# The end of a fused Mamba, RNN and expert kernel: the last expert placed behind the steps of the recurrence

## What was changed

The order of TensorE's work at the end is rewritten. The h2b pass of chunk 6 goes into the last unit, and so do the loads of xi (chunks 0 to 6), of the last chunk's operands and of the expert's weights. GpSimd multiplies and adds the last chunk's residual operands ahead (its output becomes x1 * g + x, to which out * g is added). The output product's first three of four terms come before the last sums of states. The second layernorm goes by quarters, two of them on ScalarE and two on VectorE. The last chunk's wi result is written straight to the recurrence's buffer in SBUF. Its expert is cut into 32 pieces, one behind each of the first 32 steps of the recurrence, with the sums of the expert held in PA over all eight hidden blocks. Its gelu is 0.5 x (1 + tanh(...)) from VectorE and a plain ScalarE tanh, and its silu goes the same way, so no table is loaded. The recurrence's input is copied by VectorE into PSUM two steps ahead in place of an identity product. x2, g2 and out are laid out so that a DMA piece has 4 KB in place of 1 KB, and the final stage has eight buffers for the output and three PSUM areas.

```diff
@@ slot_jobs, head is None
-                + [(("h1", post, m), 2, 44) for m in range(4, 8)])
+                + [(("h1", post, m), 2, 44) for m in range(4, 8)] + [(("h2b", post, h), 6, 50) for h in range(2)])
...
+LAST_HALF = 34
+RNN_STEPS = SEGL - 1 + VERIFY
+def ffn_piece(n):
+    kind, i = divmod(n, 8)
+    return (("h1", 0), ("h2", 0), ("h1", 4), ("h2", 4))[kind] + divmod(i, 2) if kind < 4 else None
+def h1_step(m):
+    return 16 * (m // 4) + 2 * (m % 4) + 1
...
         def by_step(x, c):
-            return x[c * TC:(c + 1) * TC, :].rearrange("(k t j) d -> j k t d", t=NT, j=SEGL // NT)
+            return x[c * TC:(c + 1) * TC, :].rearrange("(k j t) d -> j k (t d)", t=NT, j=SEGL // NT)
...
@@ SyncE, in the last unit
+                if s == NU - 1:
+                    yield end(s, ("wi", post, 1), 9)
+                    load_post(post + 1)
+                    load_post_x(post + 1)
+                    for c in range(NCH - 1):
+                        load_xi(c)
...
@@ TensorE, after the last unit
+            for h in range(2):
+                bank = open_job(("out", unit, h))
+                for j in range(2):
+                    for k in range(ET - 1):
+                        pe.matmul(bank[:, j * DM:(j + 1) * DM], cols(zs[:, k, :], 2 * h + j), woutT[:, k, :],
+                                  start=(j == 0 and k == 0), stop=False, skip_group_check=True)
             for j in range(4):
                 sum_states(ET * NU - 1, j)
...
+            def expert(n):
+                if ffn_piece(n) is None:
+                    return
+                kind, first, i, half = ffn_piece(n)
+                k = first + i
+                name = ("h1", last, k)
+                if kind == "h1":
...
+                    mm = pe.matmul(job_psum(name), w1[:, half, i * P:(i + 1) * P], xT[:, half, :], start=(half == 0), stop=(half == 1))
...
+                else:
...
+                    pe.wait_ge(ge_ok, k + 1)
+                    for j in range(2):
+                        t = 2 * half + j
+                        mm = pe.matmul(PA[:, half, j * DM:(j + 1) * DM], cols(hid[:, i, :], t), w2[:, i, :],
+                                       start=(k == 0 and j == 0), stop=(k == MH - 1), skip_group_check=True)
...
+            for n in range(RNN_STEPS):
...
-                    pe.matmul(rnn_bank(n, m), ident[:], xi[:, :, m, j, :], start=True, stop=False)
+                    pe.wait_ge(pre_ok, n - 1)
...
                 mm.then_inc(rnn_sum, 1)
+                expert(n)
...
@@ VectorE, beside the steps
+            def load_sums(n):
+                j = n + 1 if n < SEGL - 1 else n - (SEGL - 1)
+                dve.wait_ge(rnn_tanh, n)
+                dve.tensor_copy(UX[:, n % 2, 0:DT * NSEG].rearrange("p (m c k) -> p m c k", m=DT, k=SPC), state(xi, j)).then_inc(pre_ok, 1)
...
+            steps = {h1_step(m): m for m in range(MH)}
+            for n in range(RNN_STEPS):
+                if 2 <= n + 2 < RNN_STEPS:
+                    load_sums(n + 2)
+                if n - 1 in steps:
+                    gelu_take(steps[n - 1])
+                    gelu_square(steps[n - 1])
+                if n - 2 in steps:
+                    gelu_cube(steps[n - 2])
+                if n - 4 in steps:
+                    gelu_end(steps[n - 4])
...
@@ GpSimd, in the last unit
+                    if s == NU - 1 and p == 26:
...
+                        pool.tensor_tensor(p1[:], p1[:], p2[:], ALU.mult).then_inc(q_mul, 1)
+                    if s == NU - 1 and p == 28:
...
+                        pool.tensor_tensor(p1[:], p1[:], p3[:], ALU.add).then_inc(q_ok, 1)
...
@@ VectorE, the final stage
-                F = (PD, UX)[c % 2]
+                F = (PD[:], UX[:], PA[:, 0:2])[c % 3]
                 dve.wait_ge(fin_tr, c + 1)
-                if c >= 3:
-                    dve.wait_ge(stored[c % 3], 16 * (c // 3))
```

More of the change, by code:

```diff
@@ L154 @@
             + [("cv", 0, m) for m in range(ET)] + [("dbc", 0)] + [("dl", 0, m) for m in range(2)])
[L155 to L158, removed]
+EPILOGUE = ([("out", NU - 1, h) for h in range(2)] + [("tr2", NCH - 1, d) for d in range(DT)]
+            + [("wi", NCH - 1, m) for m in range(DT)] + [("h1", NCH - 1, m) for m in range(MH)])
 ORDER = PROLOGUE + [name for s in range(NU) for name, _, _ in slot_jobs(s)] + EPILOGUE
@@ L238 @@
             if (name[0] == "f2" and name[1] not in (1, 2) or name[0] in ("h2a", "h2b")) and name[2] == 0]
+GELU_SCALE, GELU_CUBE = 0.7978845608028654, 0.044715
+LAST_HALF = 34
+W2_ALL = sum(n for _, n in W2_LOADS)
+RNN_STEPS = SEGL - 1 + VERIFY
[4 more added lines that the diff above has]
+    return 16 * (m // 4) + 2 * (m % 4) + 1
 def layer_loads(unit):
@@ L286, in build @@
         gather = sb(top, "gather", [P, CH])
-        winx = sb(top, "winx", [P, DT, ED])
         winz = sb(top, "winz", [P, DT, ED])
@@ L349, in build, with flat @@
             g2a = sb(st, "g2a", [P, NCH, NT, DM])
-            fin = sb(st, "fin", [P, 3, NT, DM])
+        def flat(x):
+            return x.rearrange("p t d -> p (t d)")
+        fin = [flat(t[:]) for t in (p1, p2, p3, gb)] + [flat(t[:, 2 * h:2 * h + 2, :]) for t in (zs, hid) for h in range(2)]
         PD = psum("PD", [P, BANKS, TC])
@@ L482, in load_h2 @@
             def load_h2(c, half):
-                job_ready(sp, w2_before(c, half))
+                if c == NCH - 1 and half:
+                    sp.wait_ge(h2_done, 4)
+                else:
+                    job_ready(sp, w2_before(c, half))
                 sp.dma_start(w2[:], a["h2w"][c, half]).then_inc(w2_in, 16)
@@ L559, in store_xi, with load_xi, load_back @@
                 sp.dma_start(xi_d[c], xi_st).then_inc(xi_out, 16)
+            def load_xi(c):
+                if c == 0:
+                    job_ready(sp, ("x", NU - 1, ET - 1))
+                    for m in (ET - 2, ET - 1):
+                        job_ready(sp, ("cv", NU - 1, m))
+                        job_ready(sp, ("z", NU - 1, m))
+                    wait(sp, "raw", NU)
+                    wait(sp, "ms_ok", NT * NCH)
+                    sp.wait_ge(x1_out, 16 * NCH)
+                    sp.wait_ge(xi_out, 16 * (NCH - 1))
+                    sp.dma_start(whT[:], a["whT"]).then_inc(rnn_in, 16)
+                sp.dma_start(xi[:, c].rearrange("p m t j k -> p m (t j k)"), xi_d[c]).then_inc(rnn_in, 16)
+            def load_back(dst, src, c):
+                sp.dma_start(flat(dst[:, c]), by_step(src, c)).then_inc(back_in, 16)
             def next_x(s):
@@ L630, in beside @@
                     store_g(chunk(head))
+                if s == NU - 1:
+                    yield end(s, ("h1", post, 7), 1)
+                    load_h1(post + 1, 0)
+                    yield end(s, ("h2b", post, 1), 1)
+                    load_h2(post + 1, 0)
                 if late is not None:
@@ L666, in _ @@
                         load_c(s + 1, h)
-                if post_chunk(s + 1) is not None:
+                if s + 1 < NU and post_chunk(s + 1) is not None:
                     load_post(post_chunk(s + 1))
             last = NCH - 1
-            load_h1(last, 0)
-            load_h2(last, 0)
-            load_post_x(last)
+            store_g2(last - 1)
+            wait(sp, "mul", NP * NU)
+            wait(sp, "keep", NP * NU)
+            wait(sp, "gate", ET * NU)
+            sp.wait_ge(x2_out, 16 * last)
@@ L673, in _ @@
+            for c in range(4):
+                load_back(x2a, x2_d, c)
             store_x2(last)
-            store_xi(last)
+            for c in range(4, last):
+                load_back(x2a, x2_d, c)
             load_h1(last, 1)
-            load_h2(last, 1)
[L677 to L683, removed]
@@ L684, in _ @@
-            store_g2(last)
-            sp.wait_ge(g2_out, 16 * NCH)
[L686 to L691, removed]
+            sp.wait_ge(g2_out, 16 * last)
@@ L692, in _ @@
+            for c in range(4):
+                load_back(g2a, g2_d, c)
+            sp.wait_ge(x2_out, 16 * NCH)
+            load_back(x2a, x2_d, last)
+            load_h2(last, 1)
+            for c in range(4, last):
+                load_back(g2a, g2_d, c)
+            sp.wait_ge(last_g2, 2)
+            sp.dma_start(rows(g2_d[last * TC:NCH * TC, :]), gb[:]).then_inc(g2_out, 16)
+            sp.wait_ge(g2_out, 16 * NCH)
+            load_back(g2a, g2_d, last)
             for c in range(NCH):
@@ L693, in _ @@
                 sp.wait_ge(fin_ok, c + 1)
-                sp.dma_start(by_step(out[0], c), fin[:, c % 3]).then_inc(stored[c % 3], 16)
-            for b in range(3):
-                sp.wait_ge(stored[b], 16 * len(range(b, NCH, 3)))
+                sp.dma_start(by_step(out[0], c), fin[c]).then_inc(stored, 16)
+            sp.wait_ge(stored, 16 * NCH)
         @block.tensor
@@ L861, in _ @@
                 upto(NG)
+            last, unit = NCH - 1, NU - 1
+            wait(pe, "gate", ET * NU - 1)
+            pe.wait_ge(wout_in, 16 * layer_loads(unit))
+            for h in range(2):
```

(182 more changed lines are left out.)

125 lines of the change are left out of this document (76 added, 49 removed).

## The computation

```python
xn = layernorm(x)
s = two_mamba_layers(xn)                 # ED 512, 16 states, conv of 4, associative scan over 4096 tokens
g = silu(expert(xn, relu))               # 256 -> 512 -> 256
x = x + s * g
xn = layernorm(x)
# RNN over 4096 tokens:
#   xi = xn @ Wi.T + bi ; h = tanh(xi[t] + h @ Wh.T + bh)
s = rnn(xn)
# eight experts of 1024 hidden, each for its own 512 consecutive tokens
g = silu(gelu_tanh(xn @ W1[c] + b1[c]) @ W2[c] + b2[c])
out = x + s * g
```

## The kernel as it stood

| what | us |
|---|---|
| time, median of 3 runs | 2359.45 (2356.3 to 2359.93) |
| the profiled execution's own time | 2358.18 |
| its span | 2356.1 |
| VectorE busy | 1944.9 (83%) |
| TensorE matmul busy | 1889.4 (80%) |
| GpSimd busy | 1498.9 (64%) |
| ScalarE busy | 1430.6 (61%) |
| granted TensorE clock, mean, as a share of full | 0.906 |

### Its profile

One profiled execution on the slowest core, in us unless ns is written; L12 is line 12 of the kernel. 1 busy time (PEld: TensorE's weight loads), 2 busy tenths in 40 slices (PEclk: granted clock), 3 DMA queues, 4 the chain that ended last, 5 costly groups with the idle time before them and its releaser, 6 DMA issues. The chain is left out here.

```text
span 2356.1 us, 25077 instructions
## 1 busy us (share of the span) xinstructions
PE 1889.4 (80%) x6774; PEld 918.4 (39%) x6774; DVE 1944.9 (83%) x1887; ACT 1430.6 (61%) x2169; POOL 1498.9 (64%) x1188
## 2 busy tenths in 40 slices
PE   5796869788977989788978989788978986676596
PEld 2343234334433444334433444334433442233385
DVE  0899999989988899889988999889988999992003
ACT  3666657667675776567675776577675866563221
POOL 0677677768776677668776777668776777771000
PEclk9898879899998999899988999899989998797797
DMA  3223233424342323424243322423242322321252
GB/s 122 65 72 102 76 89 81 135 59 138 83 141 81 101 69 108 140 74 127 82 138 84 108 81 86 150 75 115 83 155 57 88 66 60 109 82 47 85 160 72
DMA packets 117031, 226.52 MB, mean 96 GB/s; under 512 B 10318, under 2 KB 42830, under 8 KB 115100
## 3 DMA queue, kind: packets, MB, share of 16 engines
q1 hardware_dynamic: 116892, 224.92, 32.7%
HBM read 131.55 MB, written 26.21 MB: 67 GB/s over the span
## 5 line engine op out<-in xcount | busy, mean ns | idle before, releaser
L1231 DVE TENSOR_TENSOR_SCAN ring<-PA,carry,bx 128x512 f32<-128x512 f32 x1024 | 1256.9, 1266 | 83.9 <-ACT PA L1140 76.1
L1421 POOL TENSOR_TENSOR ring<-ring,crep 128x1024 f32<-128x1024 f32 x512 | 1208.0, 2359 | 40.9
L1140 ACT ACTIVATE PA<-dx,acol 128x512 f32<-128x512 f32 x1024 | 690.1, 686 | 522.2 <-DVE ring L1231 484.0
L1219 DVE TENSOR_TENSOR bx<-UX,brep 128x1024 f32<-128x1024 f32 x512 | 615.7, 1204 | 93.4 <-PE UX L820 71.5
L1418 POOL COPY carry<-ring 128x2 f32<-128x2 f32 x512 | 108.8, 213 | 454.3 <-DVE ring L1231 451.7
L820 PE MATMUL UX<-u,sel 128*128 128x512 f32 x512 | 283.1, 637 | 54.2 <-POOL u L1409 38.4
L832 PE MATMUL PY<-ring,gather 128*32 128x512 f32 x2048 | 270.3, 650 | 68.9 <-POOL ring L1421 68.9
L727 PE MATMUL PD<-xc,cdiag 128*128 128x512 f32 x512 | 258.7, 637 | 41.4 <-ACT xc L1050 32.1
L727 PE MATMUL PD<-xT,w 128*128 128x512 f32 x384 | 180.5, 604 | 18.9 <-ACT gb L1094 10.9
L738 PE MATMUL PD<-w,hid 128*128 128x256 f32 x768 | 191.8, 387 | 0.0
L727 PEld LDWEIGHTS PD<-xc,cdiag 128*128 128x128 f32 x512 | 102.0, 204 | 184.3 <-issue 184.3
(11 more groups left out here) (109 smaller groups left out, 1650.2 us busy)
## 6 DMA issues: line engine op xcount, KB each, us to landing
dx<-delta SPq DMA_DIRECT2D x256, 256.0 KB, 4.2
brep<-bc_d SPq DMA_DIRECT2D x64, 256.0 KB, 3.8
crep<-bc_d SPq DMA_DIRECT2D x64, 256.0 KB, 3.4
cdiag<-in_cdiag SPq DMA_DIRECT2D x14, 1024.0 KB, 6.0
p<-in_L_attn_x SPq DMA_DIRECT2D x16, 512.0 KB, 5.0
w<-in_h1w SPq DMA_DIRECT2D x16, 512.0 KB, 4.6
w<-in_h2w SPq DMA_DIRECT2D x16, 512.0 KB, 4.1
winx<-in_winT SPq DMA_DIRECT2D x14, 512.0 KB, 4.7
```

The lines of the kernel that those rows point to most:

```text
L1140: act.activation(PA[:, g % 3, :], dx[:, k % 3, :], ACT.Exp, scale=acol[:, layer(s), i:i + 1]).then_inc(S["a_ok"], 1)
L1219: dve.tensor_tensor(bx[:, pair % 3], UX[:, k % 2, :].unsqueeze(1).broadcast_to([P, 2, TC]), brep[:, h:h + 2, :], ALU.mult).then_inc(S["bx_ ...
L1231: dve.tensor_tensor_scan(ring[:, g % RING, :], PA[:, g % 3, :], bx[:, g // 2 % 3, g % 2, :], carry[:, layer(s), i:i + 1], ALU.mult, ALU.ad ...
L1421: pool.tensor_tensor(ring[:, g:g + 2, :], ring[:, g:g + 2, :], crep[:, h:h + 2, :], ALU.mult).then_inc(S["mul"], 1)
```

## A guess before measuring

The kernel stays nearly as it is until the scans end; one dependent chain (normalisation and expert, recurrence, output) sets the last 225 us. Sum: 89 less 7, plus 9, less 4, is 87 us less, about 2272 us, range 2260 to 2292.

## Measured

Change in run time: -3.5%.

The changed kernel takes 2276.48 us (median of 4 runs, 2273.94 to 2279.78) against 2359.69 us before in the same runs. The ratio is 0.9647, with a 95% interval of 0.9635 to 0.9658: 83.2 us less. The whole difference lies behind the last unit's start: there the two traces are still some 0.3 us apart (a scan starts at 1999.62 us before and at 1999.31 us after). In the table the gate is VectorE's multiplication of the last summed states (zs<-PY), and the wi product named further on is the one that makes the recurrence's input, xn @ Wi.T.

A forecast was written before the change was run, and what follows sets the result against it.

The forecast's parts named there:

- The first term: Between the last gate and the recurrence's first product: 17 to 20 us stay of 107.8, so about 89 us go.
- The recurrence: Steps with a piece of the expert: 0.15 to 0.3 us more each, 5 to 9 us given back over 32 steps.
- VectorE's gelu: In the recurrence's steps: up to 1.9 us of VectorE work in a step, which may add some time.
- taking the identity products out saves almost nothing: In the recurrence: its loop goes through the tanh and the identity products fit in between, so removing them gains almost nothing.
- The last unit: In the scans' last unit: the h2b pass and two GpSimd operations cost up to 5 us, 4 in the sum.
- The end: Final stage: eight buffers let the multiply-add pairs run through in 20 us, last store shorter; 8 to 10 us less.
- The mis-sized term: At the kernel's end: the last store was to be shorter, within the 8 to 10 us less there.

## Looking back

### Why the prediction was right, and where it was not

The forecast was 2272 us, 87 us less, from a sum of four terms: 89 us less between the last gate (VectorE's multiplication behind the last scan) and the recurrence, 7 us more in the recurrence, 9 us less at the end, and 4 us more in the last unit of the scans. Measured were 2276.48 us, 83.2 us less. The first term carried the forecast and came true; two of the three small ones were off by more than half their size.

**The main cause: the last chunk's expert and the loads of xi left the chain between the last gate and the recurrence.** I forecast 89 us less from the last gate's multiplication to the recurrence's first product, and the traces show 89.6 us (107.8 against 18.2 us), in three parts. Up to GpSimd's root of the variance the stretch fell from 21.2 to 6.6 us. An h2b pass (the second half of the second product of the expert of the chunk before), which kept TensorE until 8.6 us after the gate, no longer stands before the output product, and three of that product's four terms now run ahead of the gate: what stays of it behind the gate took 1.99 us in place of 7.07. From the root to the first wi product, which makes the recurrence's input, the normalisation in quarters brought 6.1 down to 4.9 us. From the first wi product to the first step it fell from 80.6 to 6.8 us. That is 73.8 us: 14.6 us of it were the issue and the landing of the xi loads (2227.16 to 2241.71), and 59.3 us the expert and its stores.

Two runs size the parts. With the same 32 pieces of the expert put in a row before the recurrence the kernel took 2306.78 us, 30.3 us more, and the recurrence started 30.5 us later after the gate. With xi loaded only when the last wi product was done it started 13.7 us later, and the kernel took 2290.28 us. The other 28.8 us of the expert (59.3 less 30.5) are what its old form took beyond the new one in a row; this is a difference of two traces, as no run changed the form alone. Between 2161 and 2222 us the old chain ran with a mean granted clock of 0.76 to 0.82, where that of the new form in a row was 0.85 and then 1.00, it held three table loads of 1.28 us, each gelu waited for a whole half, and its output buffer waited 5.6 us for a store (2190.17 to 2195.73). How these share the 28.8 us was not measured apart. By the Trainium skill (TensorE: Matmul & The Clock Gate, Part 1: The HAM clock gate) the array's clock is throttled by default and activity releases it; the traces agree, with 0.98 and 1.00 in the recurrence before and after, and 0.76 to 0.82 in the old chain with its waits.

**The recurrence: forecast 7 us longer, measured 4.8.** I estimated 0.15 to 0.3 us more in each of the 32 steps with a piece of the expert. It was 0.125 us (1.755 against 1.63 us), 4.0 us in all: the eight recurrent records take 0.89 us of TensorE's time and the piece 0.86, and the tanh is hidden behind the piece. VectorE's gelu held no step up. A second weight load that landed 15.4 us after its issue made one step 2.58 us long, 0.8 us more than the others, and the plain steps add 0.9 us. About 1 us comes back at the start: before, the first products ran at a granted clock of 0.50 behind TensorE's wait for xi, and the first two tanhs lay 2.99 us apart, against 1.68 us after.

**A sentence that fell: that taking the identity products out saves almost nothing.** In the kernel before, an identity product put each step's input into PSUM while TensorE waited for the tanh; the change has VectorE copy it. The sentence was read from a step that waited for its tanh. With a piece in the gap TensorE is the limit, and everything on it counts. With the identity products put back alone the kernel took 2290.13 us, 13.7 us more, and a step with a piece 2.20 us in place of 1.755. The sum did not suffer, as it had the next step start right behind the piece.

**The last unit: forecast up to 5 us (4 in the sum), from the h2b pass and GpSimd's two operations; measured 10.2, from something else.** This is the step that failed most. The scans ended 8.1 us later. Of that 7.1 us are one stall: seven loads of xi, 512 KB each, were issued in one burst ahead of a dx load that the scans needed, and it took 12.2 us to land. The other 1 us stood there before the burst: TensorE had kept VectorE waiting for 0.74 and 0.83 us at 2073 to 2076 us. With the xi loads issued behind the unit, and all else kept, the stall was gone, the last scan ended at 2126.5 and not 2135.4 us, before it did in the old kernel (2127.4), and the kernel took 2271.14 us. So the h2b pass and GpSimd's operations held no scan up. In that run dx also went out 4.7 us earlier in SyncE's order and landed in 7.6 us; both the queue's order and the full DMA engines had delayed it. The early loads of xi stood in no term of my sum. The other 2.2 us, between the scans' end and the gate, come from TensorE: the h2b pass ran until 2135.2 us, the early output products behind it until 2140.5, and only then the last sums began, though GpSimd had been done at 2138.3.

**The end: forecast 8 to 10 us less, measured 3.6.** The forecast had the eight multiply-add pairs run through in 20 us, and from first multiplication to last add it was 19.3 us, as the eight buffers leave it no store to wait for. But before it had been only 23.6 us, so 4.4 us could come from there: VectorE's five waits for a store had been 3.9 us in all. The mis-sized term is the last store, which I took to be shorter. From the last add to the end it was 6.9 us before and 7.5 us after. The eight stores need 19.9 us at the 211 GB/s that they run at, about as long as VectorE, so the last ones queue. With 1 KB pieces alone the rate was 193 GB/s and the tail 9.2 us; the kernel took 2279.12 us, a difference that the intervals don't separate.

That the total came so close is in part luck. A loss over twice as large as the sum had in the last unit (10.2 against 4 us), and less than half the gain at the end (3.6 against 9), together 11.6 us, were set off by 2.2 us from a cheaper recurrence, by 0.6 us ahead of it, and by 5.1 us by which the medians (83.2 us) lie further apart than the two traced spans (78.1 us). Of these, 3.3 us are that the changed kernel's traced execution lay above its median; no row stands behind them.

### What to carry to other kernels

A serial loop that waits for another engine in each step is a place to put independent work: 32 pieces of 0.86 us cost 0.125 us a step here where in a row they delayed the recurrence by 30.5 us. Put in there, they turn the loop's limit from the wait to the engine, so whatever else that engine did for free in the gap (here an identity product, 0.445 us a step) must now be moved off it. A bulk load moved earlier must not be issued in front of a small load that the bound engine waits for (here a stall of 7.1 us), nor so late that the chain waits for it (here 13.7 us): give it the first place where nothing urgent follows, and look at the landing time of the next load behind it.

### What the runs showed of the hardware

A step with fewer products in it took longer. In the plain steps of the recurrence, those without a piece, the identity products between two groups of recurrent ones made a step of 1.63 us, and without them it took 1.695 us, at a granted clock of 1.00 in both. The difference lies between the tanh's end and the next product: 0.06 us with them, and 0.14 to 0.15 us without. It showed in both kernels with identity products and in all five without. Two readings fit, and no run here took them apart: that TensorE's idle gap delays the restart, or that the extra wait of TensorE for VectorE's copy costs time, although the copy itself had ended over 1 us earlier.

Behind 15.17 us of idle TensorE time the first eight recurrent records took 1.71 us at a granted clock of 0.50, against 0.89 us at 1.00 in the other steps.

Stores of 512 KB from SBUF ran at 211 GB/s in 4 KB pieces and 193 GB/s in 1 KB pieces, with the DMA engines' share at about a half, while loads reached 414 GB/s.
